# Attention output sums kept as channels by queries: moved by DMA in place of transposes

**Trace summary.** The page is one execution under the profiler, slowest core; times in us unless marked ns, Lnnn a source line. Parts: engine busy times, 40 slices in busy tenths (PEclk is TensorE's granted clock), DMA queues, the critical chain, the costliest instruction groups (busy, mean ns, idle before and its releaser), DMA issues. The chain is left out here.

```text
span 1606.8 us, 41101 instructions
## 1 busy us (share of the span) xinstructions
PE 1484.2 (92%) x13303; PEld 498.5 (31%) x13303; DVE 1315.7 (82%) x2882; ACT 1280.7 (80%) x1606; POOL 335.0 (21%) x445
## 2 busy tenths in 40 slices
PE   6787899999999899998999899989999999999999
PEld 4444312222322223222222222222222232223227
DVE  6898789899888788887888788878887888888606
ACT  3232229999989888997899788988898889989985
POOL 5566305420011001100110011001110011002506
PEclk9898759999999999999999999999999999999999
DMA  6333400221122112211221122111120122111206
GB/s 224 106 127 100 133 19 2 55 60 45 27 49 58 37 41 57 57 41 42 56 57 41 42 57 57 41 42 38 46 59 20 35 56 57 27 33 35 80 1 209
DMA packets 67647, 95.17 MB, mean 59 GB/s; under 512 B 17989, under 2 KB 52437, under 8 KB 67170
## 3 DMA queue, kind: packets, MB, share of 16 engines
q1 hardware_dynamic: 52384, 59.01, 13.8%
q0 software_dynamic: 10512, 29.44, 7.1%
q10 hardware_dynamic: 4530, 3.90, 0.8%
HBM read 67.74 MB, written 24.15 MB: 57 GB/s over the span
## 5 line engine op out<-in xcount | busy, mean ns | idle before, releaser
L1121 ACT ACTIVATE probs<-st_ps 128x1024 f32<-128x1024 f32 x1024 | 1019.4, 1036 | 44.8 <-PE st_ps L1362 31.4
L1148 DVE TENSOR_REDUCE chunk_max<-wide_ps 128x1 f32<-128x512 f32 x1276 | 849.5, 687 | 179.3 <-PE wide_ps L1349 172.2
L1377 PE MATMUL o_ps<-probs,vh 128*32 128x256 f32 x8192 | 661.0, 395 | 33.3 <-issue 18.2
L1362 PE MATMUL st_ps<-q_st,k_st 51*128 51x512 f16 x2048 | 641.4, 385 | 0.0
L1349 PE MATMUL wide_ps<-k_st,q_st 48*128 48x512 f16 x1276 | 467.4, 394 | 7.4 <-DVE chunk_max L1148 2.3
L1090 ACT ACTIVATE apart_abs<-wide_ps 128x512 f32<-128x512 f32 x384 | 232.2, 605 | 134.7 <-PE wide_ps L1349 111.1
L1349 PE MATMUL wide_ps<-f_st,q_st 48*128 48x512 f16 x768 | 302.0, 395 | 14.7 <-DVE chunk_max L1148 12.9
L1377 PEld LDWEIGHTS o_ps<-probs,vh 128*32 128x32 f32 x8192 | 162.0, 108 | 380.3 <-issue 312.9
L1154 DVE CUSTOM_DVE_ANT_0 fold_sum<-wide_ps,apart_abs 128x512 bf16<-128x512 f32 x384 | 261.2, 680 | 3.2 <-PE wide_ps L1349 3.2
L1349 PEld LDWEIGHTS wide_ps<-k_st,q_st 48*128 48x128 f16 x1276 | 116.2, 93 | 324.6 <-issue 196.9
L1028 POOL COPY vh<-v_sb 128x256 f32 (+1 forms) x32 | 12.5, 397 | 918.7 <-ACT o_acc L1107 915.5
(11 more groups left out here) (146 smaller groups left out, 936.1 us busy)
## 6 DMA issues: line engine op xcount, KB each, us to landing
q_st<-qk_parts SPq DMA_DIRECT2D x192, 64.0 KB
k_st<-qk_parts SPq DMA_DIRECT2D x192, 64.0 KB
qk_parts<-parts SPq DMA_DIRECT2D x16, 512.0 KB, 2.9
ffn_sorted<-y_tile SPq DMA_DIRECT2D x40, 128.0 KB, 4.2
xn<-xn_sb SPq DMA_DIRECT2D x8, 512.0 KB, 3.5
xc_sb<-in_L_attn_x_dram SPq DMA_DIRECT2D x32, 128.0 KB, 2.7
out_dram<-y_sb SPq DMA_DIRECT2D x32, 128.0 KB, 2.5
x_sb<-in_L_attn_x_dram ACTq DMA_DIRECT2D x6, 512.0 KB, 3.8
```

Source lines behind the costliest of these rows:

```text
L1121: nc.scalar.activation(probs[kt % P_BUFS][:, half * (L // 2):(half + 1) * (L // 2)], st_ps[half][:], ACT.Exp, scale=scale).then_inc(exp_do ...
L1148: nc.vector.tensor_reduce(maxima[:, qt, j:j + 1], wide_ps[k % WIDE][:], AX_X, ALU.max).then_inc(wide_read, 1)
L1362: mm = nc.tensor.matmul(st_ps[half][:, c * 512:(c + 1) * 512], k_st[u][HALF:HALF + RA, kt * P:(kt + 1) * P], q_st[u][HALF:HALF + RA, j * 5 ...
L1377: last = nc.tensor.matmul(o_ps[VW * c:VW * (c + 1), half * OQ:(half + 1) * OQ], vh[u][:, kt, :], probs[kt % P_BUFS][:, q:q + OQ], start=(k ...
```

**Timings so far.**

| what | value |
|---|---|
| median of 3 executions | 1610.61 us |
| the profiled execution's own time | 1608.61 us |
| its span in the trace | 1606.8 us |
| mean granted TensorE clock | 0.962 |
| TensorE (PE) busy | 1484.2 us, 92% |
| VectorE (DVE) busy | 1315.7 us, 82% |
| ScalarE (ACT) busy | 1280.7 us, 80% |
| GpSimd (POOL) busy | 335.0 us, 21% |
| `o_acc` copies, first and last start | 280.5 us and 1562.3 us |
| GpSimd product of 128x512 float32 in SBUF (`qcos`), mean | 1273 ns |
| input tile of stage C, issue to landing, median | 2.7 us |

**Task.**

```python
xn = layernorm(x)                                  # x: 2 x 2048 x 256, float32
qkv = xn @ w_qkv + b_qkv                           # 16 heads of 16 channels
q, k = rope(q), rope(k)
w = softmax(q @ (k / sqrt(16)).T, axis=-1)         # 2048 x 2048 for each of 2 x 16 heads
attn = (w @ v).reshape(2, 2048, 256) @ w_out + b_out
idx = argmax(xn @ sign(tile_sigs).T, axis=-1)      # one of 8 experts for each token
ffn = (xn @ W[idx]) + b[idx]
out = x + attn + ffn
```

**Change tried.** Two buffers `o_acc` alternate. After each slot SyncE issues eight DMAs from the one that is ready: four move the strips of 16 channels by 512 queries to their place in `o_t` (128 channels by 2048 queries for each group of eight heads), and four spread the row of sums of exponentials over 128 partitions by 16 columns (`den`). Behind kt 3 of the next slot VectorE takes the reciprocals of `den`; SyncE writes them to DRAM and reads them back broadcast over the head's 16 partitions (`rden_t`). Once for each eight heads GpSimd multiplies `o_t` by `rden_t` in four pieces of 128x512: three times in stage B, the last time in stage C after eight bias additions. The transposes of `o_acc`, the two products on VectorE, and in stage C the gathering, transposing and copying of each tile are removed; the projection reads `o_t` directly. The columns of `vh` behind the 16 channels are all 1.0 in place of a 1.0 and 15 zeros. The scores' queries are read as two pieces of 256 with a stride, so that a strip of `o_ps` holds 512 consecutive queries. The loops of SyncE and GpSimd in stage B, and all of stage C's, are written out.

```diff
+def take_rden(dve, nc, slot, u, den, rden, o_moved, rden_done, rden_out):
+    a = u % 2
+    dve.wait_ge(o_moved[a], 16 * MOVES * ((slot - u) // 2 + u // 2 + 1) if isinstance(slot, int) else
+                (slot - u) * (8 * MOVES) + 16 * MOVES * (u // 2 + 1))
+    if not (isinstance(slot, int) and slot < 2):
+        dve.wait_ge(rden_out, slot * 16 - 16)
+    nc.vector.reciprocal(rden[a][:], den[a][:]).then_inc(rden_done, 1)
+def move_o(sp, slot, o_acc, o_t, den, o_moved):
+    a, first, g = slot % 2, slot % GROUP_HEADS * DH, slot // GROUP_HEADS
+    for c in range(QC):
+        sp.dma_start(o_t[first:first + DH, g, c * 512:(c + 1) * 512], o_acc[a][VW * c:VW * c + DH, :]).then_inc(o_moved[a], 16)
+        sp.dma_start(den[a][VW * c:VW * (c + 1), :],
+                     o_acc[a][VW * c + DH:VW * c + DH + 1, :].rearrange("a (p n) -> a p n", p=VW)).then_inc(o_moved[a], 16)
+def spread_rden(sp, slot, rden, rden_t, rden_dram, rden_done, rden_out, rden_in, normed):
+    first = slot % GROUP_HEADS * DH
+    sp.wait_ge(rden_done, slot + 1)
+    sp.dma_start(rden_dram[slot].rearrange("(p n) -> p n", p=P), rden[slot % 2][:]).then_inc(rden_out, 16)
+    sp.wait_ge(rden_out, 16 * (slot + 1))
+    if slot:
+        sp.wait_ge(rden_in, 16 * slot)
+    if slot >= GROUP_HEADS:
+        sp.wait_ge(normed, slot // GROUP_HEADS)
+    sp.dma_start(rden_t[first:first + DH, :], rden_dram[slot].partition_broadcast(DH)).then_inc(rden_in, 16)
+def normalise(pool, nc, g, o_t, rden_t, o_moved, rden_in, normed):
+    pool.wait_ge(rden_in, 16 * GROUP_HEADS * (g + 1))
+    for a in range(2):
+        pool.wait_ge(o_moved[a], 16 * MOVES * GROUP_HEADS // 2 * (g + 1))
+    for c in range(QC):
+        last = nc.gpsimd.tensor_tensor(o_t[:, g, c * 512:(c + 1) * 512], o_t[:, g, c * 512:(c + 1) * 512],
+                                       rden_t[:, c * 512:(c + 1) * 512], ALU.mult)
+    last.then_inc(normed, 1)
...
             pool.memset(weigh[:], float(2 * D)).then_inc(weigh_done, 1)
             pool.memset(weigh_b[:], 2.0).then_inc(weigh_done, 1)
-            for n in range(HEAD_BUFS):
-                pool.memset(vh[n][:], 0.0).then_inc(vh_zero, 1)
             pool.memset(shift[:], 0.0)
             pool.memset(ones[:], 1.0)
-            pool.wait_ge(vh_zero, HEAD_BUFS)
             for n in range(HEAD_BUFS):
-                pool.memset(vh[n][:, :, DH:DH + 1], 1.0)
+                pool.memset(vh[n][:, :, DH:VW], 1.0)
             pool.wait_ge(weights_in, 16)
...
+    O_AT = 3
     TURN_AT = KT - LEAD + 1
...
+                sp.wait_ge(o_read, slot)
+                move_o(sp, slot - 1, o_acc, o_t, den, o_moved)
+                if slot + HEAD_BUFS - 1 < SLOTS:
+                    load_slot(slot + HEAD_BUFS - 1)
+                i, u = divmod(slot - 1, HEAD_BUFS)
+                for c in ffn_tiles(slot - 1, i, u):
+                    store_ffn(i - 1, c)
+                spread_rden(sp, slot - 1, rden, rden_t, rden_dram, rden_done, rden_out, rden_in, normed)
+                if slot + 1 < SLOTS:
+                    load_shift(slot + 1, (slot + 1) % HEAD_BUFS)
             for c in range(2):
...
-            take_body(1, H // HEAD_BUFS - 1, BODIES - 2)
+            for slot in range(HEAD_BUFS, SLOTS):
+                take_v(slot)
+                i, u = divmod(slot, HEAD_BUFS)
+                for c in ffn_tiles(slot, i, u):
+                    fetch(i - 1, c)
+                done = slot - HEAD_BUFS + 1
+                if done and done % GROUP_HEADS == 0:
+                    normalise(pool, nc, done // GROUP_HEADS - 1, o_t, rden_t, o_moved, rden_in, normed)
             pool.wait_ge(vh_done, SLOTS)
...
-            def take_o(slot):
+            def take_o(slot, u):
                 act.wait_ge(pv_mm, slot * KT + KT)
-                nc.scalar.copy(o_acc[:], o_ps[:]).then_inc(o_read, 1)
+                if not (isinstance(slot, int) and slot < 2):
+                    act.wait_ge(o_moved[u % 2], (slot - u % 2) * (8 * MOVES))
+                nc.scalar.copy(o_acc[u % 2][:], o_ps[:]).then_inc(o_read, 1)
             def slot_work(slot, i, u):
...
                 dve.sem_inc(wide_read, 1)
-
-            def take_o(slot, use, k):
-
-
-                turned = wide_ps[k % WIDE][:].rearrange("p (t d) -> p t d", d=VW)
-                dve.wait_ge(wide_mm, use)
-                nc.vector.reciprocal(rden[:], turned[:, :, DH]).then_inc(rden_done, 1)
-                dve.wait_ge(rden_done, slot + 1)
-                tiles = o_sb[:].rearrange("p (h c t) n -> p h t c n", h=2, t=OQ // P)
-                for half in range(2):
-                    own = slice(half * KT // 2, (half + 1) * KT // 2)
-                    last = nc.vector.tensor_tensor(tiles[:, half, :, :, bass.ds(slot * DH, DH)],
-                                                   turned[:, own, 0:DH].rearrange("p (t c) d -> p t c d", c=QC),
-                                                   rden[:, own].rearrange("p (t c) -> p t c", c=QC).unsqueeze(3).broadcast_to(
-                                                       [P, OQ // P, QC, DH]), ALU.mult)
-                last.then_inc(wide_read, 1)
             def take_turned(use, k, c):
...
-                        take_o(slot - 1, first + k + 1, k)
-                        k += 1
+                        take_rden(dve, nc, slot - 1, (u - 1) % HEAD_BUFS, den, rden, o_moved, rden_done, rden_out)
                     for n, c in enumerate(ffn):
                         if kt == FFN_TURN_AT[n]:
...
-                mm = nc.tensor.matmul(st_ps[half][:, c * 512:(c + 1) * 512], k_st[u][HALF:HALF + RA, kt * P:(kt + 1) * P],
-                                      q_st[u][HALF:HALF + RA, j * 512:(j + 1) * 512], start=True, stop=True)
+                queries = q_st[u][HALF:HALF + RA, :].rearrange("a (c h q) -> a h c q", h=2, c=QC)[:, half, 2 * c:2 * c + 2, :]
+                mm = nc.tensor.matmul(st_ps[half][:, c * 512:(c + 1) * 512].rearrange("p (c q) -> p c q", c=2),
+                                      k_st[u][HALF:HALF + RA, kt * P:(kt + 1) * P], queries, start=True, stop=True)
                 if c:
...
-            def turn_o(slot, k):
-
-                pe.wait_ge(o_read, slot + 1)
-                for c in range(KT // QC):
-                    mm = nc.tensor.transpose(wide_ps[k % WIDE][:, c * P:(c + 1) * P], o_acc[:, c * P:(c + 1) * P], ident_sb[:])
-                mm.then_inc(wide_mm, 1)
-
             def turn_tokens(m, k, c):
...
                         scores(slot, u, kt, j)
-                    if kt == O_AT and not known(slot, 0):
-                        bank_free(pe, slot, i, u, k)
-                        turn_o(slot - 1, k)
...
+            move_o(sp, LAST, o_acc, o_t, den, o_moved)
+            for n in range(TURN):
+                load(n)
+            spread_rden(sp, LAST, rden, rden_t, rden_dram, rden_done, rden_out, rden_in, normed)
+            for n in range(TILES):
+                store(n)
+                if n + TURN < TILES:
+                    load(n + TURN)
             for c in range(TURN):
-                sp.sem_inc(y_out[c], 16)
...
+                if n == TURN:
+                    normalise(pool, nc, LAST // GROUP_HEADS, o_t, rden_t, o_moved, rden_in, normed)
+                pool.wait_ge(x_in[n % TURN], 16 * (n // TURN + 1))
+                nc.gpsimd.tensor_tensor(x_sb[n % TURN][:], x_sb[n % TURN][:], bout_row[:], ALU.add).then_inc(xb_done, 1)
...
+                b, t = divmod(n, KT)
+                if n == KT:
+                    pe.wait_ge(normed, SLOTS // GROUP_HEADS)
+                if n >= BUFS:
+                    pe.wait_ge(sum_done, n - BUFS + 1)
                 for k in range(KD):
...
+                    last = nc.tensor.matmul(y_ps[n % BUFS][:, 0:D], o_t[:, b * KD + k, t * P:(t + 1) * P], wout_sb[:, k, :],
                                             start=(k == 0), stop=(k == KD - 1))
                 last.then_inc(y_mm, 1)
...
+            for n in range(TILES + 1):
+                if n < TILES:
+                    add_ffn(n)
+                if n:
+                    add_x(n - 1)
```

More of the change, by code:

```diff
@@ L64 @@
 SCORE_BITS = 24
+GROUP_HEADS = P // DH
+MOVES = 2 * (L // 512)
 LOG_P = P.bit_length() - 1
@@ L111, in routed_attention_kernel @@
     id_dram = nc.dram_tensor("token_of_row", (NT * P, 1), I32, kind="Internal").ap()
+    rden_dram = nc.dram_tensor("rden", (SLOTS, L), F32, kind="Internal").ap()
     y_dram = nc.dram_tensor("ffn_sorted", (NT * P, D), F32, kind="Internal").ap()
@@ L140, in routed_attention_kernel @@
         ffn_sb = v_sb
-        o_sb = keep("o_sb", [P, KT, SLOTS * DH])
-        stage_b(nc, ffn_w, ffn_b, parts_dram, fold_dram, xn_dram, id_dram, y_dram, v_sb, ffn_sb, o_sb, onehot, ident_sb, ident_h,
+        o_t = keep("o_t", [P, SLOTS // GROUP_HEADS, L])
+        rden_t = keep("rden_t", [P, L])
+        o_acc = [keep(f"o_acc{i}", [P, 512]) for i in range(2)]
+        den = [keep(f"den{i}", [P, L // P]) for i in range(2)]
```

(147 more changed lines are left out.)

25 lines of the change are left out of this document (removed).

**Effect.** Slower: a run takes 4.8% more time than it did.

The changed kernel takes 1688.19 us, the median of 4 executions (1682.64 to 1694.56), against 1611.09 us before, now of 4 executions too: a ratio of 1.0478, with a 95% interval of 1.044 to 1.0517. It is slower by 77 us.

A forecast was written before the change was run, and what follows sets the result against it. In stage B no single engine is full, TensorE nearest (282.11 of 300 us), with TensorE, VectorE and ScalarE handing banks to each other. 1610.6 - 20 (slots) + 2 (stage C) gave about 1593 us, range 1580 to 1607.

The forecast's parts named there:

- taking transposes and products away shortens a slot: Stage B: removing four transposes and two VectorE products saves 0.65 us a slot, 20 us over 31 slots.
- The new DMA chain should hide: Stage B slots: den pieces land at about 1164 us, VectorE reaches the reciprocal at 1164.3, hardly any slack, no added time.
- The way to the other side: Stage B: den rows land late, banks stall TensorE over 0.8 us a slot, about 1617 us; chance of slower 0.09.
- Stage C was forecast 2 us longer: Stage C: moving the last head and GpSimd's products delay bias additions; 44.5 us against 42.8, so 2 us added.

**Why the prediction was wrong.**

The forecast was 1593 us, and 1688 us was measured. The main cause: SyncE issues DMAs one after another, and the change put eight issues between the end of a head's sums and the store of the expert tiles, which VectorE must wait for before it can refill `y_tile`. The store left 13.9 us after the copy of the sums instead of 9.3 us. VectorE's 12 waits for that buffer took 34.1 us, where there had been 5.8 us, and each stopped TensorE. Beside them stood 65.8 us of waits for the sums' own pieces (`den`). Behind many of these stops TensorE ran on at the lower level of its clock (0.51 in one of them). Issuing the store ahead of the fifteen stack loads, nothing else changed, took the kernel from 1688.2 to 1621.9 us. Putting the eight moves behind the loads and the store, with the reciprocal five key tiles later in both kernels, took it from 1664.8 to 1593.4 us.

- That taking transposes and products away shortens a slot: right, and the size was too small. The prediction took 0.65 us a slot, which is TensorE's share alone and not, as it says, a value between that and both (0.66 and 1.15 us). With both waits out of the way the 30 slots behind the first took 1210.8 us (store ahead of the loads, fetches held back until the reciprocal) or 1214.8 us (store ahead, reciprocal late) instead of 1244.1 us, 1.1 or 1.0 us a slot. With the store in its old place behind the loads and the moves behind it, 0.8 us. How this divides between TensorE's part and VectorE's was not tested.
- "The new DMA chain should hide": this step failed, in two ways. The prediction asked only when the `den` pieces arrive for the reciprocal, and never what else stands in SyncE's queue behind the new issues. The store stood there, and it decides most of the loss.
- The second way is the arrival of the pieces. It was estimated at 7.4 us after the start of the copy, with VectorE coming at 7.7 us. VectorE comes at 7.5 us, and where GpSimd fetches nothing the pieces can be there by 7.45 us. This nearness is in part luck: eight issues took 0.5 us more than estimated (0.63 us apart, not 0.57), and the landing, 1.9 us at the most, less than the 2 to 2.7 us estimated. In slots with fetches the pieces came 8.9 to 10.6 us after the copy, since the last piece landed 2.0 to 5.0 us after the end of its issue instead of 1.9 at the most. In over half of the slots one of the eight issues took 0.9 to 2.0 us instead of 0.59, but it did so with the fetches held back too, so it is not theirs. Holding the fetches back until the reciprocal, with the store already ahead, took the kernel from 1621.9 to 1588.3 us.
- The fetches' part agrees with the Trainium skill, "DMA: Bandwidth & Descriptors", section "Issuing engines are not separate DMA queues": DMAs begun by any engine end up on the same 16 DMA engines and interleave. The same section calls the time to begin a DMA usually small beside the DMA itself; here one move took 0.59 us to issue and at most 1.9 us more to land, so it is not small, and the measurement decides.
- The first slot was not looked at. SyncE was held there until 295 us by the list of token numbers, the reciprocal waited 12.6 us, and the slot took 51.9 us instead of 37.7: 14 us of the 77. With the reciprocal five key tiles later it took 42.7 us. With the store ahead alone, the first slot is all that is left of the loss: the 30 slots behind it took 1244.9 us against 1244.1 us before.
- The way to the other side that the prediction named, a wait for `den` that stalls the banks, was real: 65.8 us of waits outside the last two heads. Its price was a stall of 0.8 us a slot and a time of 1617 us. The waits were 2.1 us a slot, (65.8 - 12.6) over 25 slots. With the store ahead, where they are 1.5 us a slot and the only ones behind the first slot, the kernel took 1621.9 us, near that price; what the prediction did not have is the second wait, and the clock. From the first copy of the sums to the last TensorE had its lower level for 102 us, where it had been 27 us. If TensorE does half as much there and were the limit all the time, these 75 us cost 38 us at the most, an estimate from the granted clocks of both traces.
- The Trainium skill, "TensorE: Matmul & The Clock Gate", section "HAM oscillation — how this bites in real kernels", describes a kernel in which the clock falls again at each wait for a DMA. The trace agrees for the long waits, with the reciprocal late: the clock fell behind all 12 waits for `y_tile`, of 4.4 to 6.7 us. Behind the changed kernel's waits for `den`, of 0.5 to 3.0 us, it fell 13 times in 25.
- Stage C was forecast 2 us longer. From the last copy to the end it took 45.1 us instead of 44.5. The course was as forecast: GpSimd's products ended 20.3 us after the last copy. But the forecast's sum of 44.5 us counts from that copy, and the 42.8 us that it is set against from 1564 us, 1.7 us behind it; and VectorE's share for 24 tiles is 21 us by its row, not 22.

The two waits hide each other. With the reciprocal five key tiles later and the store unchanged, the time fell by 23 us only, and the waits for `y_tile` grew from 34.1 to 61.4 us. With the fetches held back until the reciprocal and the store unchanged, one execution took 1676.4 us. With the reciprocal late and the store ahead the kernel took 1586.2 us, ratio 0.9846 (0.9827 to 0.9866) to the kernel before, and these two edits are worth 102 us. Not all of its gain of 25 us is the idea's: the store now leaves earlier than before the change, and the kernel before was not run with its store ahead. With the order of loads and store as before, and the moves behind them, the gain is 19 us. How much of the loss is the clock and how much the waits themselves was not separated: 61.4 us of waits for `y_tile`, with 85 us less at the lower level (38 instead of 123), were worth 78.6 us.

**What to carry to other kernels.**

When DMAs are added to an engine that issues them in order, go through everything that stands behind them in that queue and ask who waits for it; a store that frees a buffer is easily missed. Give the arrival of a transfer the time that it has beside the other engines' traffic in that very slot, not its time in a quiet one. Where TensorE is nearly full, price a long wait above its length, since its clock can fall behind it; and where removing one wait gives little, look for the next wait in the same in-order engine before giving up the cause.

**What the runs showed of the hardware.**

- A stop of TensorE of 1.87 us was followed by a stretch at granted clock 0.51; after a stretch of 4 us in which it was busy for 1.31 us, the clock was 0.50 for 4 us and 0.71 on average over the next 10. VectorE's waits of 4.4 to 6.7 us with the reciprocal late were followed by a fall 12 times in 12; of the changed kernel's 25 of 0.5 to 3.0 us, 13 were, and waits of like length (2.12, 2.55 us) were not.
- SyncE's moves from SBUF to SBUF (16 rows of 2 KB, or one row into 32 pieces of 64 B) took 0.59 us each to issue and lay 0.63 us apart, the loads of 64 KB 0.42 and 0.46 us. In 19 of 32 slots of the changed kernel one of the eight moves took 0.9 to 2.0 us to issue, and in 18 of 32 with the fetches held back; why stays open.
- Beside GpSimd's indirect fetches the last of the eight moves landed 2.0 to 5.0 us after the end of its issue; with the fetches held back, the store ahead, it was 1.9 us at the most.
